# Moving the causal diagonal mask of attention scores from TensorE to VectorE

**Profile.** How to read it: one execution, slowest core, us unless ns; L and a number is a source line. 1 busy time by engine, 2 the same in 40 slices (tenths; PEclk the granted TensorE clock), 3 DMA queues, 4 the chain that set the end, 5 groups by cost and what they waited for, 6 DMA issues and landing times.

```text
span 469.5 us, 8371 instructions; the slowest of 8 cores (453.5 to 469.5 us)
## 1 busy us (share of the span) xinstructions
PE 380.5 (81%) x3369; PEld 273.3 (58%) x3369; DVE 310.4 (66%) x545; ACT 160.7 (34%) x273; POOL 201.5 (43%) x141
## 2 busy tenths in 40 slices
PE   3009525899979988988668989999999999899986
PEld 2008502878748855766536656565665656567864
DVE  2649755998599697679474776767677676410484
ACT  2032302051150161333120343555555555544131
POOL 2315500255256251331110193958686595974200
PEclk9558856699959988999885897999999999979987
DMA  8898998699979949888790225350505221010202
GB/s 187 273 254 256 302 293 258 205 274 258 312 193 253 297 114 250 257 224 213 213 247 0 91 90 130 112 136 12 148 9 140 66 85 46 5 46 1 91 0 89
DMA packets 29798, 75.50 MB, mean 161 GB/s; under 512 B 3632, under 2 KB 13120, under 8 KB 28864
## 3 DMA queue, kind: packets, MB, share of 16 engines
q1 hardware_dynamic: 27024, 65.02, 46.6%
q0 software_dynamic: 2736, 9.96, 9.5%
HBM read 67.59 MB, written 7.35 MB: 160 GB/s over the span
## 4 chain that ended last, share of the span: by engine, by line
PE 39%; DVE 11%; DMA 10%; issue 4%; POOL 2%; SPq 1%; ACT 1%; DVEq 0%; POOLq 0%; ACTq 0%
PE psum_banks L1327 11%; PE psum_banks L1370 7%; PE psum_banks L1347 7%; PE psum_banks L1453 5%; DVE products L759 4%; DMA wmod_ring<-in_wmod_t 3%; DMA q_stack<-q_split 3%; POOL prob_sums L1190 2%; PE psum_banks L1385 2%; DMA x_rows<-in_x_rows 2%; DVE part_max L872 2%; PE psum_banks L1330 2%; DMA raw_ring<-in_wq 1%; PE psum_banks L1233 1%; DMA q_split<-rotated_lo 1%
## 5 line engine op out<-in xcount | busy, mean ns | idle before, releaser
L872 DVE TENSOR_REDUCE part_max<-psum_banks 128x1 f32<-128x512 f32 x128 | 86.5, 686 | 39.3 <-PE psum_banks L1327 24.0
L707 ACT ACTIVATE probs<-psum_banks 128x1024 f32<-128x1024 f32 (+6 forms) x112 | 75.0, 687 | 99.1 <-PE psum_banks L1351 92.8
L759 DVE CUSTOM_DVE_ANT_0 products<-wmod_ring,c_rows 128x1024 f32<-128x1024 f32 x48 | 81.3, 1693 | 31.4 <-DMA wmod_ring<-in_wmod_t 24.4
L1327 PE MATMUL psum_banks<-k_stack,q_by_sub 96*128 96x512 f32 (+1 forms) x160 | 74.5, 486 | 15.4 <-DVE part_max L872 10.1
L1190 POOL TENSOR_TENSOR prob_sums<-prob_sums,probs 128x896 f32<-128x896 f32 (+4 forms) x40 | 76.1, 1903 | 6.0 <-POOL prob_sums L1190 0.4
L1233 PE MATMUL psum_banks<-split_ring,w_kv 128*128 128x512 f32 x192 | 50.0, 421 | 25.8 <-DVE w_kv L764 25.8
L1141 POOL TENSOR_TENSOR rotated<-c_wide 128x256 f32<-128x256 f32 x12 | 13.6, 1133 | 124.0 <-DVE c_wide L851 94.2
L1124 POOL TENSOR_TENSOR split_ring<-raw_ring,split_ring 128x1024 fp32r<-128x1024 f32 x16 | 39.6, 2472 | 52.1 <-ACT split_ring L585 52.0
L1347 PE MATMUL psum_banks<-q_stack,k_stack 97*128 97x512 f32 (+4 forms) x192 | 58.4, 372 | 1.9 <-ACT probs L707 1.9
L1233 PEld LDWEIGHTS psum_banks<-split_ring,w_kv 128*128 128x128 f32 x192 | 38.8, 206 | 35.7 <-issue 27.0
L1233 PE MATMUL psum_banks<-w_kv,split_ring 128*128 128x256 f32 x384 | 53.4, 299 | 0.0
(11 more groups left out here) (144 smaller groups left out, 520.4 us busy)
## 6 DMA issues: line engine op xcount, KB each, us to landing
wmod_ring<-in_wmod_t SPq DMA_DIRECT2D x48, 512.0 KB, 7.4
raw_ring<-in_x_t POOLq DMA_DIRECT2D x16, 512.0 KB, 7.3
x_rows<-in_x_rows SPq DMA_DIRECT2D x16, 512.0 KB, 8.9
k_stack<-k_split SPq DMA_DIRECT2D x8, 512.0 KB, 5.8
wo_raw<-in_wo SPq DMA_DIRECT2D x8, 512.0 KB, 7.1
raw_ring<-in_wq SPq DMA_DIRECT2D x5, 512.0 KB, 6.6
v_all<-in_wkv SPq DMA_DIRECT2D x4, 512.0 KB, 12.9
trig<-in_trig SPq DMA_DIRECT2D x8, 256.0 KB, 9.3
```

What stands on the lines that cost most here:

```text
L707: nc.scalar.activation(dst, src, ACT.Exp, scale=SCORE_SCALE).then_inc(prob_ready, 1)
L759: nc.vector.tensor_tensor_reduce(junk[:], wm[:, i % MOD_RING], c_bc[:], 1.0, 0.0, ALU.mult, ALU.add, accum_out=mod[:, m:m + 1]).then_inc(w ...
L872: ins = nc.vector.tensor_reduce(part_max[:, s, key:key + 1], bank, op=ALU.max, axis=AX.X)
L1327: last = nc.tensor.matmul(bank[:, col:col + n], q_sub[g % 2][:, s], ks[v][0:STACK, key:key + n], start=True, stop=not diagonal)
```

**Starting point.**

| what | value |
|---|---|
| time, median of 2 runs | 473.85 us (473.63 to 474.06) |
| the profiled execution's own time | 471.32 us |
| its span (slowest core, core 7) | 469.5 us |
| spans of the 8 cores | 453.5 to 469.5 us |
| TensorE matmul busy | 380.5 us (81%) |
| VectorE busy | 310.4 us (66%) |
| ScalarE busy | 160.7 us (34%) |
| GpSimd busy | 201.5 us (43%) |
| VectorE's maxima (L872) | 128 of 686 ns, 86.5 us |
| score matmuls (L1347) | 192 of 372 ns, 58.4 us |
| mask matmuls of the scores (L1351) | 192 of 193 ns, 26.9 us |

**Task.**

```python
mod = (silu(c) @ wmod).reshape(1, 6, 1, -1)          # sa, ca, ga, sb, cb, gb
h = layernorm(x) * (1 + ca) + sa                     # x: (1, 2048, 1024)
q, k, v = rope(h @ Wq), rope(h @ Wk), h @ Wv         # 32 query heads, 8 key/value heads of 32
scores = where(causal, q @ k.T / sqrt(32), min)      # group of 4 query heads per key/value head
x = x + ga * (softmax(scores) @ v) @ Wo
h = layernorm(x) * (1 + cb) + sb
x = x + gb * top1_routed_low_rank_experts(h)         # 8 experts, rank 16
```

**Change tried.** The mask matmuls of the scores are left out. For each step VectorE waits for the scores, adds the mask to the 16 columns of each head in place in PSUM (one instruction for each key block, 64 columns in all), and only then is ScalarE's exponential released. The addition of step `t` stands ahead of VectorE's maxima of step `t`. The masks of the maxima's own products stay matmuls.

```diff
             for t in range(STEPS):
                 g, u = divmod(t, NU)
-                act.wait_ge(score_ready, t + 1)
+                act.wait_ge(score_masked, t + 1)
                 old = t - NP
...
+            def mask_scores(t):
+
+                dve.wait_ge(score_ready, t + 1)
+                for kb, at in unit_pieces(t % NU)[0]:
+                    w = width(kb)
+                    banks = 1 if GRP * w <= CH else 2
+                    own = psum[:, SCORE_BANK[t]:SCORE_BANK[t] + banks, at:at + GRP // banks * w]
+                    own = own.rearrange("p b (j n) -> p b j n", n=w)[:, :, :, 0:OWNB]
+                    mask = mask_kq.rearrange("p (b j n) -> p b j n", b=1, j=1).broadcast_to((P, banks, GRP // banks, OWNB))
+                    last = nc.vector.tensor_tensor(own, own, mask, ALU.add)
+                last.then_inc(score_masked, 1)
+
             for t in range(STEPS):
                 g, u = divmod(t, NU)
+                mask_scores(t)
                 for h, m in MAX_AFTER[t]:
                     take_max(h, m)
...
                     per_bank = GRP if GRP * w <= CH else GRP // 2
-                    parts = []
                     for j in range(0, GRP, per_bank):
                         dst = psum[:, SCORE_BANK[t] + j // per_bank, at:at + per_bank * w]
-                        nc.tensor.matmul(dst, ks[v][:, kb * P:(kb + 1) * P], qs[v][:, j:j + per_bank, OWN - w:], start=True, stop=False)
-                        parts.append(dst.rearrange("p (j n) -> p j n", j=per_bank)[:, :, 0:OWNB])
-                    for dst in parts:
-                        mask = mask_kq.rearrange("p (a n) -> p a n", a=1).broadcast_to((P, per_bank, OWNB))
-                        last = nc.tensor.matmul(dst, ident_b, mask, start=False, stop=True)
+                        last = nc.tensor.matmul(dst, ks[v][:, kb * P:(kb + 1) * P], qs[v][:, j:j + per_bank, OWN - w:], start=True, stop=True)
                 last.then_inc(score_ready, 1)
```

More of the change, by code:

```diff
@@ L334, in build_program @@
         max_ready, max_read, qmax_ready, neg_ready, neg_in = sem("max_ready"), sem("max_read"), sem("qmax_ready"), sem("neg_ready"), sem("neg_in")
-        score_ready, prob_ready, step_done, sum_added = sem("score_ready"), sem("prob_ready"), sem("step_done"), sem("sum_added")
+        score_ready, score_masked, prob_ready, step_done, sum_added = sem("score_ready"), sem("score_masked"), sem("prob_ready"), sem("step_done"), sem("sum_added")
         o_ready, o_hi_ready, o_lo_ready = sem("o_ready"), sem("o_hi_ready"), sem("o_lo_ready")
```

**After the run.** The edit cost 2.5% of the run time.

The changed kernel takes 485.43 us (median of 11 runs); the ratio to the kernel before is 1.0251 (95% interval 1.0203 to 1.0300). It is slower by 2.5%, about 11.9 us on 473.85. The ratio compares fast runs alone, as in some executions the cores of one die show a lower clock and take some per cent longer, so it is not quite the quotient of the two medians.

A forecast was written before the change was run, and what follows sets the result against it. TensorE (17.6 us a group) and VectorE (17.7 us), coupled, were taken to bound the kernel while maxima run. Gains of 6 + 1.5 + 2.4 less 2 us made about 8 us: 466 us, 456 to 476 us in 8 cases of 10.

The forecast's parts named there:

- each engine's work in a group (17.6 and 17.7 us): Per key/value head group: TensorE falls by 2.4 us to 17.6 us, VectorE rises by 3.7 us to 17.7 us.
- the two banks of maxima: While maxima run, TensorE and VectorE need the same time a group and are coupled in order through these banks.
- half of TensorE's gain as lost while maxima run: Half of the gain survives while maxima run: 1.2 us in each of groups 1 to 5, 1.5 us in group 6.
- a gain of about 8 us: Whole kernel: 6 + 1.5 + 2.4 - 2 us over the groups, giving 466 us.
- The strongest way to the slower side: Exponentials queue behind VectorE's maxima and reciprocals; VectorE over 19 us a group, period past 20.7 us, near 481 us; slower by over 2%: 0.15.
- 1.2 us were forecast: Groups 1 to 5, while maxima run: each group gains 1.2 us.
- The 2 us put down as lost in group 0: Group 0: modulation products and rotary steps stand in VectorE's queue ahead of the masks; it may lose 2 us.
- the forecast of 2.4 us for the last group: Last group: VectorE is nearly idle (2.2 of 20 us), so TensorE's whole gain of 2.4 us comes through.
- the 1.5 us for group 6: Group 6, while maxima run: a gain of 1.5 us survives.
- VectorE's term: 16 small VectorE additions in PSUM a group, about 229 ns each for 64 columns: 3.7 us a group.

**Why the prediction was wrong.**

The main cause: with the masks on VectorE, ScalarE's copy of the queries for later maxima starts 1.6 us later after its scores (2.87 instead of 1.23 us), TensorE stands still for 1.76 us (0.40 before) at step 7 of five groups, for 1.13 us in one more, and behind each gap of 1.76 us its clock is at 0.50 for 3.4 to 6.8 us. With only this copy moved two steps earlier, the changed kernel took 458.18 us, 2.4% less than the kernel before, where the change as made cost 2.5%.

- **The step that failed** is the path along which VectorE's queue acts on TensorE. The prediction counted each engine's work in a group (17.6 and 17.7 us), coupled them through the two banks of maxima, and took half of TensorE's gain as lost while maxima run; the sum came to a gain of about 8 us. It did not follow what stands behind an exponential in ScalarE's program order. The query copy does, TensorE needs it at the next step, and in the trace before this wait was already there, 0.40 us long: no slack at all for a mask that comes 1.5 us late. Sums of busy time cannot show this.
- **The clock** was left out of the sum. It was at 1.00 from 292 to 398 us on all eight cores of the kernel before, and the gaps brought it to 0.50. One stretch of a group took 6.79 instead of 4.18 us; with the masks on VectorE too, but the clock at 1.00 (the reciprocals moved later), it took 4.19 us. The trace before held the sign: its clock was at 0.50 from 284.3 to 291.5 us, behind a standstill of 1.77 us. A kernel with the masks left on TensorE and only the query copy moved one step later, which brought the same kind of gap (1.73 us), took 499.33 us, 6.7% more than before: the gap and the clock are enough without any work of VectorE's. The Trainium skill, "TensorE: Matmul & The Clock Gate", section "HAM oscillation — how this bites in real kernels", tells of a loop in which a wait in every tile throttles TensorE anew each time, with waits of some 3 to 5 us; these traces agree on the repetition, with a stretch at 0.50 behind each of the five gaps of 1.76 us, but here the shorter wait was enough. The Trainium skill, "TensorE: Matmul & The Clock Gate", section "What's actually happening", tells of two states of the clock, 1.2 and 2.4 GHz; the windows here agree: apart from the microseconds in which it changes, each shows 0.50 or 1.00.
- **The strongest way to the slower side** was named with half of its mechanism: exponentials queue behind VectorE's maxima and reciprocals, at 481 us. That the masks queue there was right, and moving the reciprocals four steps later brought the time to 470.71 us. That VectorE would then be full was wrong: it was busy for 13.1 of 20 us, and with the query copy moved two steps earlier for 16.4 to 16.8 of 20 us, while a group took 19.20 us.
- **The gain** without the gaps was of about the right size, in part by luck. With the query copy two steps earlier in both kernels, the masks on VectorE are worth 1.6%, 7.5 us on 466.75; about 8 us were forecast. Its parts: the group shortens by 0.7 us (146.6 to 141.7 us over seven intervals between the groups' last maxima), where 1.2 us were forecast. The 2 us put down as lost in group 0 did not show: the first two intervals, which hold group 0, took 46.1 us with the masks on VectorE and 47.6 us without. The part behind the last maxima is shorter by 3.3 us (64.25 to 60.95), near the forecast of 2.4 us for the last group and half of the 1.5 us for group 6, which it also holds. In the change as made this last part shows as well, 3.5 us; the gain while maxima run is buried under the gaps.
- **VectorE's term** was too large: the additions were put at 229 ns each. They last 221 ns, but in the timelines the next instruction mostly starts 0.11 to 0.13 us after one, as the two overlap, so 16 of them hold VectorE for about 2 us a group and not 3.7.

How the loss divides in a steady group, by TensorE's start times: from the scores of step 6 to the first unit of the next maxima 4.02 instead of 2.38 us, 1.64 us more, of which the longer gap is 1.36; the stretch at half clock 6.79 instead of 4.18 us, 2.61 us more; the rest of the group, with its mask matmuls gone, 1.0 us less. Together this is the 3.2 us by which the group grew (23.75 against 20.52). Of the seven intervals (medians of the eight cores) the four in the middle lost 3.1 to 3.3 us each; the first, the second and the last, which lack the long gap or the half clock or have less of it, lost 0.9 to 1.1 us each. What remains open is what sets the length of the half clock: 3.4 or 6.8 us behind gaps of 1.76 us, but 3.4 to 23.9 us behind gaps of 1.73 us in the kernel with its masks on TensorE and the copy one step later.

**What to carry to other kernels.**

Before work is put into another engine's queue, follow what comes behind the delayed instruction on its own engine: here a copy that had nothing to do with the mask stood behind the exponential, and TensorE was already waiting for it. A wait of a few tenths of a microsecond in the trace before, repeated in every group, marks a path without slack; move the copy or load that ends it earlier first, and judge the change afterwards. When a kernel becomes slower by more than its new waits, look at the granted clock in windows of 1 us behind them.

**What was not expected of the hardware.**

- TensorE's clock fell to 0.50 within 4 us behind all 40 standstills of 1.76 us (five on each of the eight cores of the changed kernel), behind 43 of 48 of 1.73 us (masks on TensorE, copy one step later), behind 8 of 40 of 1.29 us (reciprocals later) and behind none of 40 of 0.40 us (kernel before). So the length matters but does not decide alone; what else does, these runs don't tell. A gap of 1.73 us cost more through the clock than by itself: in the kernel with the late copy 29.1 us were lost while the gaps grew from 2.0 to 10.4 us in all.
- A small addition on VectorE in PSUM (64 columns, 221 ns) and the maximum behind it overlap by about 0.1 us: the maximum starts 0.12 us after the addition.
